# The maxima rows of the tiled attentions, issued by ScalarE instead of SyncE

## The chip, the cores and the metric

The kernel runs on the 8 cores of one Trainium2 chip. Its time is the device time, in microseconds, of the slowest core; the figure of a kernel is the median of its runs. The profile is one execution, seen on its slowest core.

## The reference

Four layers, each of the form `x = x + s * silu(f)`, where `s` is an attention and `f` a feed-forward block, both of the layer-normed x (2 batches, 1024 tokens, 128 features). What matters here are three of the four attentions:

- layer 0 (called a0): 16 heads of 8 features, causal within a window of 64 keys, both batches
- layer 1 (a1): 16 heads of 8 features made from latent projections, causal, one batch on a core
- layer 3 (a3): 16 heads of two halves of 4 features, not causal; the two softmaxes are subtracted. A core computes 256 queries

Each is `softmax(q k / sqrt(d) + mask) v`, then a projection. Between a0 and a1 lie two layers of a windowed attention with a feed-forward (f0), the feed-forward of layer 1 follows a1, and layer 2 has neither of these forms.

## The kernel before

Each core works through stages (`a0_prep`, `a0_post`, `f0_prep00`, ...), between which the compute engines meet at barriers. In the trace a0 lies at about 56 to 246 us, a1 at 760 to 965, a3 at 1157 to 1322.

A tiled attention works on *items*, one for a group of four heads of one batch: eight in a0, four each in a1 and a3. For each item there are two passes.

The first pass finds the maximum of each query's scores. PE writes scores into a ring of two PSUM tiles (`ring_use`), DVE reduces them (L1835 in a0, L1847 and L1841 in a1 and a3), and in the last use of the ring PE transposes the maxima of all queries into rows (L890). ScalarE copies the negated rows as bf16 (`high`, L1462), DVE computes what bf16 left over (`low`, L1867). These two parts are the *maxima rows*. They are then sent by DMA into two extra partitions of the query tile `B.Q` (`max_rows`, L623 in a0 and L627 in a1 and a3): four transfers an item, of 4 KB each in a0 and a1 and of 2 KB in a3.

The second pass computes the logits transposed, keys by queries, with the maxima already subtracted, since the key tile has ones in the two extra partitions. PE writes packs of 512 columns into three PSUM banks in turn (L867 to L875 in a0, L933 in a1 and a3), ScalarE takes the exponential of each (L1492), and PE weighs the values (`weigh`, L961 or L970). An item has 8 packs in a0, 40 in a1 and 32 in a3. The first pack of an item waits for its maxima rows:

```python
if q == 0 and j == 0:
    pe.wait_ge(*e["rows"]((i + 1) * 16 * 2 * a.chunks))
```

The first pass of item i+1 is interleaved with the second pass of item i by a list written ahead (`sent`); `high_after` gives the exponential n behind which ScalarE does `high(i)`: 4, 12, 20, ... 44 and 50 in a0 (item i starts at pack 8i), 30, 70 and 108 in a1, 20, 52 and 82 in a3.

The sums of the exponentials come out as extra rows of the weighed values (`take`, L1475 copies them out of PSUM). To divide by them, SyncE gathers these rows into a tile (`gather`, L640), DVE takes the reciprocal (`inverted`, L1816), SyncE writes it to DRAM (`write_back`, L646) and reads it back over 32 partitions each (`spread_out`, L654, 512 KB in a0), and POOL in a0 and a3, DVE in a1, multiplies (`even`, L738). `spread_out(s)` waits for the multiply of s-1, as there is one tile for it. The last step of each batch is divided in another way; a0's output projection of the second half of the tokens (L1006) waits for the last multiply. In DVE's program `inverted(s)` of a0 stands behind the maxima of use 3 of item s+3, and so ahead of all later maxima.

All DMAs are issued by SyncE, in one order. For a0 and item i that is: the maxima rows of i; then, from i=3 on, write_back of step i-3; from i=2 on, gather of step i-2; for i=1 to 4 the fill of query and key tiles for item i+3 (`fill`, L610, four transfers of 192 KB, waiting until the sums of item i-1 are done: four slots); at i=2 the weights of the next stage (`meanwhile`, some 4 MB); then spread_out of i-3. Before item 0's loop stand the spills of the projected queries and keys to DRAM and the first fills; at i=0, behind the rows, fills 2 and 3 and the spill of the second batch. In a1 and a3 the order is the same with three slots: fill(3) at i=1, gathers from i=2, one write_back and spread_out at i=3, the rest behind the loop.

On ScalarE the order in the second pass is: wait for the logits of pack n, exponential n, then `high` if n is in `high_after`, then in a1 copies for the next stage's lists, then `take`.

Of the kernel before, what the change touches and what calls it, by code (L numbers as in the profile page):

```python
# [242 lines left out]
def build(nc, w, out):  # L243
    with ExitStack() as ctx:
# [111 lines left out]
        c = Carver()  # L356
# [3 lines left out]
        c = Carver(c.at)  # L360
# [211 lines left out]
        def _(sp):  # L572
# [6 lines left out]
            def attention(a, e, B, meanwhile=()):  # L579
# [31 lines left out]
                              .then_inc(e["kq"][s % a.slots].sem, 16)  # L611


                def max_rows(i):
                    s, qbs = a.items[i]
                    sp.wait_ge(*e["maxed"](a.turned(i)))
                    t = slice(qbs[0] * a.block, (qbs[-1] + 1) * a.block)
                    step, n = a.max_row(1) - a.max_row(0), a.tall * a.tiles
                    for k, part in enumerate((B.hi, B.lo)):
                        row = a.max_row(0) + k  # L620
                        if a.window:
                            for r in range(a.tiles):
                                sp.dma_start(B.Q[row + r * step:row + r * step + 1, s % a.slots, :, t], part[r * n:(r + 1) * n, i % 2, :]) \  # L623
                                  .then_inc(e["rows"].sem, 16)
                            continue
                        for c in range(a.chunks):
                            sp.dma_start(B.Q[row:row + (a.tiles - 1) * step + 1:step, s % a.slots, c, t], part[c * n:(c + 1) * n, i % 2, :]) \  # L627
                              .then_inc(e["rows"].sem, 16)

                spill(0, 0, 1)  # L630
                sp.wait_ge(*e["parts"](16 * 6))
                sp.wait_ge(*e["zeroed"](1 + a.window))
# [30 lines left out]
                if a.batches == 1:  # L663
                    fill(2)
                for i in range(len(a.items)):
                    max_rows(i)
                    if i == 0 and a.batches > 1:
                        fill(2)
                        spill(1, 0, 4)
                        fill(3)  # L670
                    done = a.after_rows.get(i - 1)
                    if done is not None:
                        write_back(done)
                    if i in a.after_rows:
                        gather(a.after_rows[i])
                    s, qbs = a.items[i]
                    if qbs[0] == 0 and s >= 1 and s + a.slots - 1 < a.steps:
                        fill(s + a.slots - 1)
                    if i == 2:
                        for group in meanwhile:  # L680
                            fetch(group)
                    if done is not None:
                        spread_out(done)
# [682 lines left out]
        def _(act):  # L1366
# [72 lines left out]
            def tiled(a, e, B, after_values=None, after_maxima=None, first_lists=None, softened=None):  # L1439
                similar_at, parts_at = list_times(a) if first_lists else ({}, ())  # L1440
                soft = {parts_at[j * PARTS + 7]: j for j in range(PAIRS) if j * PARTS + 7 < len(parts_at)}

                for b in range(a.batches):
                    act.wait_ge(*e["vmm"](b + 1))
                    if b == 0:
                        act.wait_ge(*e["zeroed"](1 + a.window))
                    both = psum[:, (4 + 2 * b) * BL:(6 + 2 * b) * BL].rearrange("p (t g j e) -> p g t j e", t=QT, g=4, j=4)
                    for g in range(4):
                        act.activation(B.V[:, b, g].rearrange("p t (j n) -> p t j n", j=4)[:, :, :, 0:8], both[:, g], ACT.Copy) \
                           .then_inc(e["vset"].sem, 1)  # L1450

                if after_values:
                    after_values()


                def high(i):
                    r = a.order[i, a.ring - 1]
                    n = a.tall * a.heads
                    act.wait_ge(*e["scored"](r + 1))
                    if i >= 2:  # L1460
                        act.wait_ge(*e["rows"]((i - 1) * 16 * 2 * a.chunks))
                    act.activation(B.hi[0:n, i % 2, :], score_ring[r % 2][0:n, 0:P], ACT.Copy, scale=-1.0).then_inc(e["high"].sem, 1)  # L1462


                def take(i, q):
                    s, qbs = a.items[i]
                    b, g = divmod(s, 4)
                    half, qb, segs, first, last = a.quads[qbs][q]
                    f = i * a.fills + sum(x[4] for x in a.quads[qbs][:q])
                    act.wait_ge(*e["summed"](i * a.packs + q + 1))  # L1470
                    if a.batches > 1 and f == 0:
                        act.wait_ge(*e["parts"](16 * 6 * 2))
                        act.wait_ge(*e["other_parts"](16 * 6))
                    t = slice(b * a.queries + qb * a.block, b * a.queries + (qb + 1) * a.block)
                    act.activation(B.o[:, half, g, t], bank[a.sum_banks[f % len(a.sum_banks)]][:, 0:a.block], ACT.Copy).then_inc(e["taken"].sem, 1)  # L1475

                high(0)
                if after_maxima:
                    after_maxima()
                if a.batches == 1:  # L1480
                    act.wait_ge(*e["parts"](16 * 6 * 2))
                for i in range(len(a.items)):
                    quads = a.quads[a.items[i][1]]
                    for q in range(a.packs):
                        cols = BL if a.window else sum(x[2] - x[1] for x in quads[q][2])
                        quad = i * a.packs + q
                        for j in range(a.perbank):
                            n = quad * a.perbank + j
                            act.wait_ge(*e["logits"](n + 1))
                            if n >= 8:  # L1490
                                act.wait_ge(*e["summed"]((n - 8) // a.perbank + 1))
                            act.activation(B.PT[:, n % 8, 0:cols], bank[a.logit_banks[n % len(a.logit_banks)]][:, 0:cols], ACT.Exp, scale=a.scale) \  # L1492
                               .then_inc(e["probs"].sem, 1)
                            if n in a.high_after:
                                high(a.high_after[n])
                            if n - 1 in similar_at:
                                first_lists(similar_at[n - 1])
                            if n in soft:
                                softened(soft[n])
                            if j == a.perbank - 1 and quad:  # L1500
                                last = divmod(quad - 1, a.packs)
                                if a.quads[a.items[last[0]][1]][last[1]][4]:
                                    take(*last)
                take(len(a.items) - 1, a.packs - 1)
# [1072 lines left out]
```

## Time and profile before

| | |
|---|---|
| median of 3 runs | 1334.19 us (1332.82 to 1337.3) |
| the profiled execution | 1331.88 us |
| its span on the slowest core (core 6) | 1330.2 us |
| spans of the 8 cores | 1318.7 to 1330.2 us |
| mean granted TensorE clock, core 6 | 0.836 |
| PE busy | 978.9 us, 74% |
| DVE busy | 758.5 us, 57% |
| ACT busy | 578.5 us, 43% |
| POOL busy | 240.3 us, 18% |
| DMA, mean | 56 GB/s, 74.37 MB |

The busy shares are means over stages with different limits. PE is TensorE, ACT is ScalarE, SP (or SPq, its sequencer) is SyncE. Issuing a DMA is not counted as busy. The clock is the share of full speed that TensorE was granted; 1.00 is 2.4 GHz and 0.50 is 1.2 GHz. Times inside the execution count from the start of the span.

### The profile page before, as it was taken

To read this page: it belongs to the slowest core of one execution; us is meant where nothing else is said; L and a number is where in the kernel's file an instruction comes from. 1 tells how busy PE (TensorE), PEld (TensorE's weight loads), DVE (VectorE), ACT (ScalarE), POOL (GpSimd) and SP (SyncE) were. 2 spreads that over 40 slices of the span, in tenths; PEclk is the share of its full clock that TensorE was granted. 3 is DMA by queue.
4 is the path that set the end of the run, shared out by engine and by line. 5 is a ranking of instruction groups with operands and counts; after the bars stand their busy time and mean duration, and the time that the engine had idled before them with its cause. 6 is when DMAs were issued, how large, how long until landed. Compare 5 with 4: busy or idle time off the path is not lost.

```text
span 1330.2 us, 23351 instructions; the slowest of 8 cores (1318.7 to 1330.2 us)
## 1 busy us (share of the span) xinstructions
PE 978.9 (74%) x9198; PEld 525.0 (39%) x9198; DVE 758.5 (57%) x1509; ACT 578.5 (43%) x1384; POOL 240.3 (18%) x254
## 2 busy tenths in 40 slices
PE   5565775876967897787687667997895447596996
PEld 2333442335435333543533244332245334272343
DVE  2732221575674458557644655876669991456751
ACT  3323332356455335645633412675540002343685
POOL 2100011550540027036002001223200004000001
PEclk9768778888988898898898775999885557796998
DMA  3566311151151005205240070100000004120000
GB/s 99 136 153 162 67 56 51 30 123 37 40 123 49 0 29 120 65 18 121 50 154 0 1 168 0 25 3 25 27 1 2 1 1 142 27 81 1 17 11 21
DMA packets 45597, 74.37 MB, mean 56 GB/s; under 512 B 13743, under 2 KB 18008, under 8 KB 44720
## 3 DMA queue, kind: packets, MB, share of 16 engines
q1 hardware_dynamic: 45488, 72.88, 21.4%
q8 instruction: 73, 1.20, 0.4%
q14 instruction: 36, 0.29, 0.1%
HBM read 36.06 MB, written 11.72 MB: 36 GB/s over the span
## 4 chain that ended last, share of the span: by engine, by line
PE 43%; DVE 20%; SPq 14%; DMA 9%; ACT 7%; issue 6%; POOL 1%; PEld 0%; PEldq 0%; ACTq 0%; DVEq 0%
SPq L709 9%; DMA arena<-arena 5%; PE psum L970 4%; PE psum L933 4%; DMA arena<-dens 3%; PE psum L900 3%; DVE m_part L1847 3%; DVE arena L1994 2%; PE psum L1107 2%; PE psum L790 2%; PE psum L805 2%; PE psum L1123 2%; PE psum L1125 2%; PE psum L1131 2%; PE psum L773 2%
## 5 line engine op out<-in xcount | busy, mean ns | idle before, releaser
L1492 ACT ACTIVATE arena<-psum 128x512 f32<-128x512 f32 (+1 forms) x352 | 187.7, 582 | 165.8 <-PE psum L875 89.6
L1847 DVE TENSOR_REDUCE m_part<-psum 128x2 f32<-128x1024 f32 (+1 forms) x128 | 146.8, 1185 | 43.3 <-PE psum L900 30.1
L2434 POOL TENSOR_TENSOR arena<-arena 128x512 f32<-128x512 f32 x64 | 108.0, 1703 | 257.6 <-DVE arena L1994 257.2
L933 PE MATMUL psum<-arena 128*128 128x256 bf16 (+2 forms) x448 | 95.7, 313 | 18.5 <-ACT arena L1492 8.5
L1428 ACT ACTIVATE arena<-psum,arena 128x128 f32<-128x128 f32 x256 | 91.2, 430 | 27.0 <-DVE arena L1800 27.0
L1994 DVE SCALAR_TENSOR_TENSOR arena<-psum,arena 128x512 f32<-128x512 f32 x128 | 86.9, 744 | 14.2 <-ACT arena L1576 11.6
L773 PE MATMUL psum<-arena 64*64 64x128 f32 x1024 | 47.7, 339 | 53.7 <-DMA arena<-arena 30.3
L970 PE MATMUL psum<-arena 128*32 128x256 f32 (+3 forms) x896 | 76.7, 448 | 4.5 <-POOL arena L2409 3.6
L738 POOL TENSOR_TENSOR arena<-arena 128x1024 f32<-128x1024 f32 (+1 forms) x13 | 20.7, 1601 | 326.5 <-DMA arena<-dens 326.5
L1797 DVE TENSOR_REDUCE arena<-psum 128x8 f32<-128x1024 f32 x32 | 39.2, 1224 | 64.3 <-PE psum L777 63.8
L900 PE MATMUL psum<-arena 24*128 24x512 bf16 (+4 forms) x320 | 59.1, 386 | 13.6 <-DVE m_part L1847 6.1
L2409 POOL TENSOR_SCALAR_AFFINE_SELECT arena<-arena 128x128 f32<-128x128 f32 x128 | 36.4, 309 | 176.7 <-ACT arena L1492 176.6
L933 PEld LDWEIGHTS psum<-arena 128*128 128x128 bf16 x448 | 33.5, 99 | 86.8 <-ACT arena L1492 48.2
L1428 ACT ACTIVATION_READ_ACCUMULATOR arena<-psum,arena 128x1 f32 x256 | 67.5, 270 | 0.0
L1094 PE MATMUL psum<-hT,arena 128*128 128x512 f32 x128 | 60.5, 595 | 6.6 <-DVE hT L1942 5.0
L773 PEld LDWEIGHTS psum<-arena 64*64 64x64 f32 x1024 | 37.8, 170 | 64.6 <-issue 35.0
L1253 PE MATMUL psum<-arena 128*128 128x16 bf16 x1536 | 41.2, 172 | 28.6 <-issue 27.8
L1835 DVE TENSOR_REDUCE m_all<-psum 128x8 f32<-128x1024 f32 x32 | 38.8, 1218 | 37.5 <-PE psum L856 25.1
L1576 ACT ACTIVATE arena<-psum 128x1024 f32<-128x1024 f32 x32 | 32.8, 1024 | 51.9 <-PE psum L1094 51.9
L1253 PEld LDWEIGHTS psum<-arena 128*128 128x128 bf16 x1536 | 40.8, 101 | 31.9 <-issue 31.8
L1976 DVE SCALAR_TENSOR_TENSOR arena<-arena 128x1024 f32<-128x1024 f32 x32 | 49.4, 1545 | 4.6 <-POOL arena L2434 4.6
L790 PE MATMUL psum<-w_ident,arena 128*128 128x128 f32 x256 | 39.3, 304 | 13.2 <-DVE arena L1784 8.7
(284 smaller groups left out, 1886.0 us busy)
## 6 DMA issues: line engine op xcount, KB each, us to landing
arena<-arena SPq DMA_DIRECT2D x256, 64.0 KB, 2.0
arena<-parts SPq DMA_DIRECT2D x48, 192.0 KB, 8.2
arena<-arena SPq DMA_DIRECT2D x60, 128.0 KB, 2.4
arena<-dens SPq DMA_DIRECT2D x10, 512.0 KB
arena<-in_f_w SPq DMA_DIRECT2D x2, 2048.0 KB
parts<-arena SPq DMA_DIRECT2D x5, 576.0 KB, 4.2
arena<-in_f_tab SPq DMA_DIRECT2D x1, 2048.0 KB
parts<-arena SPq DMA_DIRECT2D x10, 192.0 KB, 4.0
```

The costliest lines, as they stand in the source:

```text
L709: sp.dma_start((BF.Q, BF.K)[x][row:row + 32, 2 * four + h // 2, blk(n)], staged[32 * h:32 * h + 32, i % 4, half, :]) \
L773: pe.matmul(dst[HALF * h:HALF * h + HALF, r * BL + g * P:r * BL + (g + 1) * P].rearrange("p (k x) -> p k x", k=2), BF.Q[rows, g, u * P + H ...
L790: mm = pe.transpose(bank[4 + r][:, g * P:(g + 1) * P], BF.P[:, u % 4, r, g, :], R["ident"][:, :])
L900: mm = pe.matmul(dst[:, at:at + x1 - x0], B.Q[a.key_rows(h, False), slot, c, qt * P:(qt + 1) * P], keys_of(h, False, slot, c, slice(x0, x1 ...
L933: mm = pe.matmul(dst[:, at:at + q1 - q0], keys_of(r, True, slot, c, slice(kt * P, (kt + 1) * P)), B.Q[a.key_rows(r, True), slot, c, base + ...
L970: mm = pe.matmul(dst[r, q0:q1], B.V[:, b, g, kt, r], p, start=first and k == 0, stop=last and k == len(segs) - 1, skip_group_check=True)
L1253: mm = pe.matmul(bank[2 * v + q][:, at_s * 2 * KEY_LOW:(at_s + 1) * 2 * KEY_LOW], onea[:, v, t, :, e], onew[:, x, v, t, :, e], start=(x == ...
L1428: act.activation(BF.P[:, u % 4, r, g, :], score_ring[u % 2][:, r * BL + g * P:r * BL + (g + 1) * P], ACT.Exp, bias=BF.low[:, u, r, g:g + 1 ...
L1492: act.activation(B.PT[:, n % 8, 0:cols], bank[a.logit_banks[n % len(a.logit_banks)]][:, 0:cols], ACT.Exp, scale=a.scale) \
L1847: dve.tensor_reduce(row[:, h0:h1 + 1:h1 - h0], score_ring[r % 2].rearrange("p (r x) -> p r x", r=2)[:, :, 0:x1 - x0], AX_X, ALU.max).then_ ...
L1994: dve.scalar_tensor_tensor(out=into, in0=bank[2 * (i % 2) + half], scalar=V[:, 2 * x + half:2 * x + half + 1], in1=table, op0=ALU.mult, op ...
L2434: pool.tensor_tensor(by_cos[:, i % 2, half], by_cos[:, i % 2, half], by_sin[:, i % 2, half], op).then_inc(e["sum"].sem, 1)
```

## The change

`max_rows` moves from SyncE's program to ScalarE's, with the same transfers and semaphores. ScalarE sends the rows of item 0 right behind `high(0)`, and those of item i behind the exponential that follows the one with `high(i)`: 5, 13, 21, ... 45 and 51 in a0, 31, 71 and 109 in a1, 21, 53 and 83 in a3. It waits there until DVE's `low(i)` is done. SyncE keeps all other transfers in their order; in a0 it keeps the one wait for item 0's maxima ahead of fill(2) and the second batch's spill.

```diff
@@ SyncE, attention(a, e, B)
-                def max_rows(i):
-                    s, qbs = a.items[i]
-                    sp.wait_ge(*e["maxed"](a.turned(i)))
-                    t = slice(qbs[0] * a.block, (qbs[-1] + 1) * a.block)
-                    step, n = a.max_row(1) - a.max_row(0), a.tall * a.tiles
-                    for k, part in enumerate((B.hi, B.lo)):
-                        row = a.max_row(0) + k
-                        if a.window:
-                            for r in range(a.tiles):
-                                sp.dma_start(B.Q[row + r * step:row + r * step + 1, s % a.slots, :, t], part[r * n:(r + 1) * n, i % 2, :]) \
-                                  .then_inc(e["rows"].sem, 16)
-                            continue
-                        for c in range(a.chunks):
-                            sp.dma_start(B.Q[row:row + (a.tiles - 1) * step + 1:step, s % a.slots, c, t], part[c * n:(c + 1) * n, i % 2, :]) \
-                              .then_inc(e["rows"].sem, 16)
...
                 for i in range(len(a.items)):
-                    max_rows(i)
                     if i == 0 and a.batches > 1:
+                        sp.wait_ge(*e["maxed"](a.turned(0)))
                         fill(2)
                         spill(1, 0, 4)
                         fill(3)
@@ ScalarE, tiled(a, e, B, ...)
+                def max_rows(i):
+                    s, qbs = a.items[i]
+                    act.wait_ge(*e["maxed"](a.turned(i)))
...
+                                act.dma_start(B.Q[row + r * step:row + r * step + 1, s % a.slots, :, t], part[r * n:(r + 1) * n, i % 2, :]) \
+                                  .then_inc(e["rows"].sem, 16)
...
                 high(0)
+                max_rows(0)
                 if after_maxima:
                     after_maxima()
...
                             if n in a.high_after:
                                 high(a.high_after[n])
+                            if n - 1 in a.high_after:
+                                max_rows(a.high_after[n - 1])
                             if n - 1 in similar_at:
                                 first_lists(similar_at[n - 1])
```


## Rows read from the trace of the kernel before

**Rows 1.** The page's third part: DMA queue, kind: packets, MB, share of 16 engines

```profile
q1 hardware_dynamic: 45488, 72.88, 21.4%
```

**Rows 2.** Busy time of each engine in four stretches of a0, clock, DMA

```profile
56.00:250.00 194.00, 127.24 (x2335) 73.56 (x2335) 51.45 (x58) 54.94 (x107) 23.55 (x11) 0.77 0.37 96
95.00:101.00 6.00, 6.00 (x106) 4.02 (x110) 1.23 (x1) 1.79 (x3) 0.00 (x0) 0.50 0.00 0
111.00:120.00 9.00, 9.00 (x276) 5.82 (x271) 3.86 (x4) 4.69 (x9) 0.00 (x0) 1.00 0.36 85
121.00:134.00 13.00, 0.00 (x0) 0.00 (x0) 1.01 (x1) 0.12 (x1) 0.00 (x0) 0.60 0.92 284
```

**Rows 3.** Waits of 56 to 250 us: who for whom, total, times, longest

```profile
PE psum L867 <- DMA arena<-arena: 41.5, 8, 14.2
```

**Rows 4.** PE's timeline in a0: start, us, what, idle time before and its releaser

```profile
94.99 0.29 PE L867 MATMUL psum<-w_masks,w_identb 128*128 128x128 bf16 x1 [4.96 <-DMA arena<-arena]
110.38 0.23 PE L867 MATMUL psum<-w_masks,w_identb 128*128 128x128 bf16 x1 [1.60 <-DMA arena<-arena]
...
134.99 0.29 PE L867 MATMUL psum<-w_masks,w_identb 128*128 128x128 bf16 x1 [14.24 <-DMA arena<-arena]
...
154.62 0.29 PE L867 MATMUL psum<-w_masks,w_identb 128*128 128x128 bf16 x1 [6.88 <-DMA arena<-arena]
```

**Rows 5.** SyncE's DMA issues in a0, in order of time

```profile
114.17 3.17 SPq L610 DMA_DIRECT2D arena<-parts  x4
...
122.09 3.10 SPq L623 DMA_DIRECT2D arena<-arena  x4
...
141.17 1.76 SPq L610 DMA_DIRECT2D arena<-parts  x4
142.97 0.57 SPq L654 DMA_DIRECT2D arena<-dens  x1
143.85 2.47 SPq L623 DMA_DIRECT2D arena<-arena  x4
...
163.01 0.57 SPq L654 DMA_DIRECT2D arena<-dens  x1
...
177.08 0.58 SPq L654 DMA_DIRECT2D arena<-dens  x1
...
189.95 0.57 SPq L654 DMA_DIRECT2D arena<-dens  x1
...
224.72 0.53 SPq L654 DMA_DIRECT2D arena<-dens  x1
```

**Rows 6.** PE's timeline at the end of a0, the second projection

```profile
235.34 9.20 PE L1006 MATMUL psum<-arena 128*128 128x512 f32 x16 [17.01 <-POOL arena L738]
```

**Rows 7.** Line L709, the moves between tiles: duration of an issue in ns, landing

```profile
L709 SPq DMA_DIRECT2D arena<-arena x256: 511/591/1943, 256.7 to 642.7; - x128
DMA to landing us min/median/max: 1.9/2.0/3.5
```

**Rows 8.** DVE's timeline beside the weights' transfers

```profile
135.21 0.55 DVE L1816 RECIPROCAL arena<-arena 64x64 f32<-64x64 f32 x1 [13.19 <-DMA dens<-arena]
```

**Rows 9.** POOL's timeline, the first multiply by spread denominators

```profile
154.00 2.35 POOL L738 TENSOR_TENSOR arena<-arena 128x1024 f32<-128x1024 f32 x1 [84.97 <-DMA arena<-dens]
```

**Rows 10.** Timeline of a1 around item 2's rows

```profile
879.34 2.37 ACT L1492 ACTIVATE arena<-psum 128x512 f32<-128x512 f32 x4 [0.54 <-PE psum L933]
881.99 0.12 PEld L933 LDWEIGHTS psum<-arena 128*128 128x128 bf16 x2 [0.84 <-ACT arena L1492]
```

**Rows 11.** Timeline of a3 around item 3's rows

```profile
1284.44 2.30 SPq L627 DMA_DIRECT2D arena<-arena  x4
1285.18 3.76 ACT L1492 ACTIVATE arena<-psum 128x512 f32<-128x512 f32 x7
```

**Rows 12.** DVE's timeline in a1

```profile
894.18 0.53 DVE L1816 RECIPROCAL arena<-arena 64x64 f32<-64x64 f32 x1
...
919.15 3.02 DVE L738 TENSOR_TENSOR arena<-arena 128x1024 f32<-128x1024 f32 x1 [3.39 <-DMA arena<-dens]
```

More of the change, by code:

```diff
@@ L1453, in tiled @@
                     after_values()
+                def max_rows(i):
+                    s, qbs = a.items[i]
+                    act.wait_ge(*e["maxed"](a.turned(i)))
+                    t = slice(qbs[0] * a.block, (qbs[-1] + 1) * a.block)
+                    step, n = a.max_row(1) - a.max_row(0), a.tall * a.tiles
+                    for k, part in enumerate((B.hi, B.lo)):
+                        row = a.max_row(0) + k
+                        if a.window:
+                            for r in range(a.tiles):
+                                act.dma_start(B.Q[row + r * step:row + r * step + 1, s % a.slots, :, t], part[r * n:(r + 1) * n, i % 2, :]) \
+                                  .then_inc(e["rows"].sem, 16)
+                            continue
+                        for c in range(a.chunks):
+                            act.dma_start(B.Q[row:row + (a.tiles - 1) * step + 1:step, s % a.slots, c, t], part[c * n:(c + 1) * n, i % 2, :]) \
+                              .then_inc(e["rows"].sem, 16)
                 def high(i):
```

## Prediction

> **What bounds the kernel now.** I read the queues first: all transfers of the program that instructions issue are on one queue [rows 1], SyncE's. Then the stretches: in the first tiled attention (a0, 56 to 250 us) PE is busy 127 of 194 us, so something else sets the pace there [rows 2]. The waits of that stretch name it: PE stands 41.5 us before L867, the first matmul of a pack's logits, eight times, for a transfer between arena tiles, and these are the maxima rows [rows 3]. The PE timeline gives the single waits, of which the reader should see the pattern: 4.96, 1.60, 14.24 and 6.88 us before items 1 to 4 [rows 4]; the other four of the eight come to 13.8 us together. SyncE's timeline tells why. The rows of item 3 are issued at 122.09, behind a fill (114.17) and the weights; from 121 to 134 the DMA engines are 0.92 busy at 284 GB/s [rows 2], and the rows are usable only at 134.99. The rows of item 4 are issued at 143.85, within 3 us of a fill (141.17) and a spread (142.97) and behind both, and are usable at 154.62 [rows 4, 5].
>
> The stage does not end on these waits, though. It ends on a chain that SyncE walks once per step: spread_out, a multiply on POOL, the next spread_out. Its seven spreads are issued from 142.97 to 224.72 [rows 5], and PE's second projection waits 17.01 us for the last multiply and starts at 235.34 [rows 6]. So what the change is worth in a0 is how much earlier spread 0 starts, and what the rounds lose.
>
> **What is removed and moved.** SyncE loses 64 issues (32 in a0, 16 each in a1 and a3) and fifteen of its sixteen waits for maxima; ScalarE gains the 64 issues and sixteen waits. No byte changes, and no work of PE, DVE or POOL.
>
> **Step 1, landing.** The trace has no transfer issued by ScalarE, so the landing is bounded. Below: 2.0 us, the median of the 64 KB tile moves at L709 that meet little traffic [rows 7]. Above: as now, 134.99 less the end of the issues of item 3's rows (122.09 + 3.10), some 10 us [rows 4, 5]. I take 2.5 us, near the lower end, because the backlog stands in SyncE's queue and the rows would have one of their own; they are 16 KB an item (four transfers of 4 KB), against some 4 MB of weights.
>
> The Trainium skill (DMA: Bandwidth & Descriptors, Queues, rings and completion order) says that SP and ACT each own a ring on every DMA engine and that an engine alternates between its rings packet by packet. By that rule the landing stays near the lower end. No run here shows it yet.
>
> **Step 2, up to the weights (a0).** Item 1: the wait of 4.96 us falls to about 1, since ScalarE issues one exponential (0.6 us) later than SyncE did. After its long wait item 1 ran at a granted clock of 0.50 (1.2 GHz) from 95 to 101, item 2 after a short one at 1.00 (2.4 GHz) from 111 to 120 [rows 2]; item 1 took 13.8 us (94.99 to 110.38 less 1.60), item 2 took 10.4 (110.38 to 134.99 less 14.24) [rows 4]. So 4.0 and 3.5 us are won, 7.5 in all. Item 2's rows met little: nothing is won there. The fill at 114.17, which waits for a sum of item 1, goes to 106.7, and the weights behind it. They hold the queue until DVE gets its gathered denominators at 135.21, after 13.19 us of waiting [rows 8], 21 us after that fill; now until 127.6.
>
> **Step 3, where the stall goes.** Item 3 no longer waits for the weights; DVE does. Its reciprocal (L1816) sits in program order ahead of the later maxima and needs a gather that SyncE has behind the weights. PE can run about five packs of item 3 and then stands until about 128. The reward is that item 2's second sum, which releases the fill of 141.17, comes early, at about 119. Spread 0 then waits only for its own denominators, behind the weights: 127.6 instead of 142.97 [rows 5], 15.4 us earlier.
>
> **Step 4, the rounds.** Spread 0 to spread 1 took 20.0 us (142.97 to 163.01) because the fill between them waited for item 3's sum, which waited for late rows. The spread with a fill beside it reaches POOL 11.0 us after its issue, and POOL multiplies 2.35 us [rows 5, 9]: 13.4, and with item 3's sum at about 141 and the fill's issue I take 15.6; 4.4 us are won. Spread 1 to 2 stays at 14.1. Spread 2 to 3 was 12.9 (177.08 to 189.95): SyncE stood at the wait for item 6's maxima with the write-back behind it; 11.6 without, the mean of the three rounds from 189.95 to 224.72; 1.3 won. The last rounds stay. Sum: 15.4 + 4.4 + 1.3 = 21.1; I take 20, leaving 1 us for rows that lie among other packets.
>
> **Step 5, ScalarE's issues in a0.** Four issues took SyncE 2.5 us for item 4 (143.85) [rows 5]. On ScalarE they stand in front of the next exponential, 0.6 us of them beside the one that still runs. What hides them is that PE has up to three packs of logits ahead, and then waits for the rows anyway; without that cover they would cost 1.9 us an item.
>
> **Step 6, a1.** Here rows are seldom waited for and PE follows ScalarE closely: four exponentials run end to end from 879.34 in 2.37 us, and the next weight load waits 0.84 us for them [rows 10]. SyncE needs 2.1 to 2.3 us for four issues, as in a3 [rows 11]; of that 0.6 passes while the exponential ahead of them still runs, so 1.5 us reach PE, in items 1 and 2 (the first item has nothing behind it): +3.0. Bounds: 0, if the issue runs beside queued exponentials, and 7.2, if each issue costs the 1.943 us that is the longest at L709 [rows 7]. For item 3 there is a gain: DVE waits 3.39 us at 919.15 for spread 0, whose write-back stood in SyncE behind that item's rows. The reciprocal that it waits for is done at 894.7, so spread 0 lands by about 905 and that wait goes [rows 12]; the lists DVE does ahead of it come 1.3 us later, as ScalarE copies them. Won: 2.1. Sum for a1: +0.9.
>
> **Step 7, a3.** The chain runs PE to ScalarE to PE; after item 3's rows seven exponentials run end to end (1285.18, 3.76 us), beside SyncE's four issues of 2.30 us [rows 11]. 1.5 for items 1 and 2 and 1.75 for item 3: +4.75. Its early spreads gain nothing, since the end waits for the last pack.
>
> **Sum.** -20 + 0.9 + 4.75 = -14.35 on the profiled 1331.88: 1317.5. The median of the runs is 2.3 above that execution, so 1320 is forecast for it, 1.1% down.
>
> **Rivals.** *No overtaking.* ScalarE's rows queue behind SyncE's bytes on the engines all the same. The one queue of the profile can't refute it; the engines were 0.92 busy just then [rows 2]. Items 1 to 4 keep their waits, the weights their time; only spread 3 comes 1.6 us earlier, and a1 and a3 lose 5.65: +4.0, 1338, slower, at the edge of what can be told. It decides from landings of 8 us and more. The Trainium skill (DMA: Bandwidth & Descriptors, Issuing engines are not separate DMA queues) speaks for this one: transfers of all issuers run on the same 16 engines and interleave, and a second issuer saves only issue time. By that sentence the sum would be this rival's. No run here bears on it yet.
>
> *Half the gain.* Rows land after 4 to 6 us, or the fills and the weights crowd the earlier spreads: spread 0 comes 10 instead of 15.4 us earlier and round 0 wins nothing, a0 -11, net -5.4: 1329.
>
> *Dear issues.* An issue costs ScalarE over 1.0 us instead of 0.55. Six items times 3.3 us then pay back the 20; at 1.4 us each (5.0 an item after the 0.6) they cost 30, a1's 2.1 is lost, net +10: 1344. For it: the longest L709 issue; against it: its median of 591 ns [rows 7].
>
> **Chances.** A difference under 0.3% (4 us) can't be told from none. Forecast 0.64, all of it faster. Half the gain 0.14: 0.10 faster, 0.04 the same. No overtaking 0.14: 0.06 the same, 0.08 slower. Dear issues 0.08: 0.01, 0.02 and 0.05. Together faster 0.75, same 0.12, slower 0.13. The forecast's own range is 1310 to 1328: a0 from -24 (spread rounds also shrink) to -14, a1 and a3 from -2 to +9. For 8 in 10 I reach to 1308 and up to 1334, which leaves out most of no overtaking and of dear issues.
>
> **What would show it.** A second queue with 64 issues on ScalarE; rows landing about 2.5 us after their last issue; waits at L867 of some 10 instead of 41.5 us in all; a DVE wait at L1816 of about 15 us beside the weights; the first spread near 128 and the second projection near 215; in a1 no wait before DVE's first multiply; in a1 and a3 gaps of 1.5 us on ScalarE behind each item's rows. If the L867 waits stay over 30 us, step 1 is wrong; if they go and the projection stays after 225, steps 3 and 4 are.

## The result, and the profile after

The changed kernel takes 1322.76 us (median of 13 runs, 1310.33 to 1374.8); the kernel before, run beside it, 1335.71 (13 runs, 1329.76 to 1365.94). The ratio is 0.9889, 95% interval 0.9858 to 0.992: faster by 1.1%, where 1320 (1.1% down) was forecast. Its profiled execution took 1322.06 us, with a span of 1320.3 on core 4, the slowest.

The first thing to do with such a result is to cut the span at marks that both kernels have, on every core, because the sum alone hides what was won and paid. Medians over the eight cores of one execution each, in us:

| stretch | before | after | forecast of the change |
|---|---|---|---|
| start to a0's second projection | 231.5 | 215.3 | -20 |
| from there to the copy of a1's values | 537.7 | 537.7 | 0 |
| from there to a1's projection | 182.4 | 179.5 | +0.9 |
| from there to the copy of a3's values | 204.4 | 205.3 | 0 |
| from there to the end (a3) | 169.2 | 172.4 | +4.75 |

So -16.2 in a0, -2.9 in a1, +0.9 behind it and +3.2 in a3 come to -15.0, where the sum of the forecast was -14.35. That the total came out so close is luck: a0 fell 3.8 us short of its term, and a1 made up the same 3.8 by a sign that was wrong. On the slowest cores the end is later still: in a3 cores 4 to 6 take 175.8 to 176.0 us, where the other five take 172.4 (below).

Some executions are slower, with part of the cores at a lower granted clock (in a0 0.81 over a stretch where the others show 1.00); the ratios leave them out, and the single cores read for a0 are not among those.

The page shows the second queue (packets, MB, share of the engines):

```profile
q1 hardware_dynamic: 43984, 72.65, 21.4%
...
q10 hardware_dynamic: 1504, 0.23, 0.1%
```

The rows of before are from core 6, so here too core 6 is read for a0. PE's waits from 56 to 250 us (total, times, longest) answer to [rows 3] and [rows 6]:

```profile
PE psum L851 <- DMA arena<-arena: 25.6, 7, 7.6
PE psum L990 <- POOL arena L722: 9.1, 1, 9.1
```

41.5 us of waiting for rows became 25.6, and the 17.0 us for the last multiply became 9.1. PE's timeline shows which items still wait (start, length, idle time before); it answers to [rows 4]:

```profile
77.07 0.27 PE L851 MATMUL psum<-w_masks,w_identb 128*128 128x128 bf16 x1 [7.60 <-DMA arena<-arena]
...
105.36 0.23 PE L851 MATMUL psum<-w_masks,w_identb 128*128 128x128 bf16 x1 [1.44 <-DMA arena<-arena]
...
122.83 0.29 PE L851 MATMUL psum<-w_masks,w_identb 128*128 128x128 bf16 x1 [5.61 <-DMA arena<-arena]
...
141.10 0.29 PE L851 MATMUL psum<-w_masks,w_identb 128*128 128x128 bf16 x1 [4.53 <-DMA arena<-arena]
```

Item 3 waits 5.6 instead of 14.2 us, item 4 4.5 instead of 6.9, item 1 not at all on this core; and from 95 to 101 us PE runs at the upper clock, not at half of it as in [rows 2] (us, busy time of PE, PEld, DVE, ACT and POOL, granted clock, DMA share, GB/s):

```profile
95.00:101.00 6.00, 6.00 (x162) 3.81 (x156) 2.49 (x3) 3.49 (x7) 0.00 (x0) 1.00 0.45 91
```

But item 0, of which the prediction did not speak, waits 7.6 instead of 4.4. ScalarE's issues of items 0, 1 and 3, four each, and SyncE's issues of the fills and spreads (L610, L638) answer to [rows 5]:

```profile
70.11 2.59 ACTq L1449 DMA_DIRECT2D arena<-arena  x4
89.90 2.45 ACTq L1449 DMA_DIRECT2D arena<-arena  x4
...
113.40 2.49 ACTq L1449 DMA_DIRECT2D arena<-arena  x4
```

```profile
110.66 2.77 SPq L610 DMA_DIRECT2D arena<-parts  x4
...
129.39 1.75 SPq L610 DMA_DIRECT2D arena<-parts  x4
131.19 0.55 SPq L638 DMA_DIRECT2D arena<-dens  x1
...
149.50 0.54 SPq L638 DMA_DIRECT2D arena<-dens  x1
...
163.27 0.54 SPq L638 DMA_DIRECT2D arena<-dens  x1
...
174.21 0.53 SPq L638 DMA_DIRECT2D arena<-dens  x1
...
205.45 0.53 SPq L638 DMA_DIRECT2D arena<-dens  x1
```

The fill ahead of the weights went from 114.17 to 110.66, spread 0 from 142.97 to 131.19, the last spread from 224.72 to 205.45, and the projection to 215.33. DVE's low part of item 3 in the kernel before and in the changed one, and its reciprocal, which answers to [rows 8]:

```profile
116.56 0.28 DVE L1867 SCALAR_TENSOR_TENSOR arena<-psum,arena 32x128 bf16<-32x128 f32 x1 [2.75 <-ACT arena L1462]
```

```profile
113.03 0.28 DVE L1871 SCALAR_TENSOR_TENSOR arena<-psum,arena 32x128 bf16<-32x128 f32 x1 [3.81 <-ACT arena L1463]
...
129.36 0.55 DVE L1820 RECIPROCAL arena<-arena 64x64 f32<-64x64 f32 x1 [10.88 <-DMA dens<-arena]
```

From these the journey of item 3's rows can be split. Before: ready at 116.84, the last issue done at 125.19, used at 134.99: 8.35 us to get out, 9.8 to land. After: ready at 113.31, out at 115.89, used at 122.83: 2.6 and 6.9. Of the 8.6 us that were won 5.8 are issue, because SyncE first issued the weights (117.4 to 122.1), and 2.9 are landing. The landing of this item does not show what a queue of its own is worth, though: before, all the weights stood ahead of the rows, and now the rows leave while SyncE issues them (113.5 to 118.6). Item 5 can be compared, whose rows leave 2.7 to 3.4 us behind a fill and 0.8 to 1.6 us behind a spread in both kernels: before, they landed 6.9 to 8.1 us after their last issue (all cores but core 5, whose clock was held down), and now 4.8 to 6.5, some 2 us earlier.

### The profile page after: what moved, and what is told of

It is laid out like the page before. It is cut to its first block, busy times and chain, and to the rows that moved or that the text cites. A ratio compares the mean times of both kernels' runs of the same rounds, so it can differ in the third digit from the quotient of the medians.

```text
span 1320.3 us, 23338 instructions; the slowest of 8 cores (1300.6 to 1320.3 us)
## 1 busy us (share of the span) xinstructions
PE 985.5 (75%) x9185; PEld 528.8 (40%) x9198; DVE 757.4 (57%) x1509; ACT 577.4 (44%) x1384; POOL 240.4 (18%) x254
## 4 chain that ended last, share of the span: by engine, by line
PE 43%; DVE 18%; SPq 14%; DMA 10%; ACT 7%; issue 5%; ACTq 2%; POOL 1%; PEld 0%; PEldq 0%; DVEq 0%
SPq L693 10%; DMA arena<-dens 5%; PE psum L954 4%; PE psum L917 4%; PE psum L884 3%; DMA arena<-arena 3%; DVE m_part L1851 2%; PE psum L1091 2%; PE psum L774 2%; PE psum L789 2%; DVE arena L1998 2%; PE psum L1107 2%; PE psum L1115 2%; PE psum L1109 2%; PE psum L757 2%
## 5 line engine op out<-in xcount | busy, mean ns | idle before, releaser
L917 PE MATMUL psum<-arena 128*128 128x256 bf16 (+3 forms) x435 | 92.7, 311 | 12.7 <-ACT arena L1494 6.5
L2413 POOL TENSOR_SCALAR_AFFINE_SELECT arena<-arena 128x128 f32<-128x128 f32 x128 | 36.5, 312 | 172.6 <-ACT arena L1494 172.4
L1237 PE MATMUL psum<-arena 128*128 128x16 bf16 x1536 | 41.5, 172 | 28.5 <-issue 27.6
```

The costliest lines, as they stand in the source:

```text
L917: mm = pe.matmul(dst[:, at:at + q1 - q0], keys_of(r, True, slot, c, slice(kt * P, (kt + 1) * P)), B.Q[a.key_rows(r, True), slot, c, base + ...
L1237: mm = pe.matmul(bank[2 * v + q][:, at_s * 2 * KEY_LOW:(at_s + 1) * 2 * KEY_LOW], onea[:, v, t, :, e], onew[:, x, v, t, :, e], start=(x == ...
```

## The experiments

Times below are ratios to the kernel before, run on the same chip in the same rounds. For a0 the three marks that matter are spread 0, the last spread, and the projection (medians over the eight cores of the profiled execution, us):

| kernel | spread 0 | last spread | projection |
|---|---|---|---|
| before | 142.3 | 221.0 | 231.5 |
| changed | 131.4 | 204.9 | 215.3 |
| changed, profiled a second time | 129.6 | 204.8 | 214.7 |
| rows of a0 alone on ScalarE | 129.8 | 203.7 | 214.0 |
| before, weights behind the last spread | 130.1 | 209.9 | 226.3 |
| before, weights once it has landed | 130.9 | 209.0 | 219.3 |
| before, item 0's rows alone on ScalarE | 138.8 | 219.7 | 230.9 |
| rows of a0 but item 0 and of a1 on ScalarE | 133.1 | 207.6 | 218.1 |
| rows of a0 and a1 on ScalarE, weights once landed | 126.8 | 199.9 | 210.2 |

Two kernels further down leave a0 as it was before (a3 alone, and a3 halved); there spread 0 came at 143.6 and 143.0 and the projection at 234.2 and 233.2. So these marks move by up to 3 us from one execution to the next, and smaller differences in the table say nothing.

**One attention at a time.** Three kernels send the rows of a0, of a3, and of a0 and a1 from ScalarE; the others stay on SyncE:

```diff
                 for i in range(len(a.items)):
+                    if a.name not in ('a0',):        # ('a3',) and ('a0', 'a1') in the other two
+                        max_rows(i)                  # SyncE's, as before
...
-                            if n - 1 in a.high_after:
+                            if a.name in ('a0',) and n - 1 in a.high_after:
                                 max_rows(a.high_after[n - 1])
```

a0 alone:

> ScalarE sends the rows of a0 alone; a1 and a3 are those of before. Stage by stage (medians over the cores) the changed kernel gained 16.2 us up to a0's second projection, gained 2.9 in a1 and lost 3.2 to 6.8 in a3. Theory (the stages add up, and the price in a3 is that of ScalarE's issues there): a0 at 215 us, a1 at 182.4 and a3 at 169.2 as before, so about 16 us under the kernel before, 1319 to 1321, ratio 0.988, and about as fast as the whole change. Rival (the loss in a3 comes from how the two batches of cores or the clock fell in that execution, not from the issues): a3 is 172 to 176 here too, and the kernel gains only 10 to 13 us.

Measured: 0.9889 (0.9845 to 0.9932), the projection at 214.0, a1 at 183.5 and a3 at 169.4 us. The stages add up: this is as fast as the whole change, since what it leaves out, 2.9 us won in a1 and 3.2 paid in a3, nearly cancels.

a3 alone:

> ScalarE sends the rows of a3 alone. Theory: all stages up to a3 as before, a3 at 172 on some cores and 176 on others instead of 169.2, so 3 to 7 us slower than before, 1339 to 1343, ratio 1.002 to 1.005; my step 7 had +4.75. Rival (the loss is not from the issues): no change within 1 us, and a3 at 169.

Measured: 1.0043 (1.0019 to 1.0068), a3 at 172.7 us in the median, 172.2 to 176.6. The rival is out: the price in a3 is real, and it comes with the rows' move.

a0 and a1:

> ScalarE sends the rows of a0 and a1, SyncE those of a3. Theory: a0 -16.2, a1 -2.9, a3 nothing: 19 us under the kernel before, about 1316, and 3 to 7 us under the whole change. Rival (what a1 shows is a shift that the next stage takes back, since the stretch from a1's projection to a3 grew by 0.9): 16 us under the kernel before, as with a0 alone.

Measured: 0.9866 (0.9827 to 0.9905); a0 215.3, a1 179.2, a3 170.2 us. a1's gain holds (the medians of the seven profiled executions with its rows on SyncE are 182.4 to 183.6 us, those of the six with them on ScalarE 179.2 to 181.6). Whether it reaches the end is not settled by the times: their intervals overlap with those of a0 alone.

**What a3 pays.** The high parts of items 0 to 3 (one row each on ScalarE) follow each other after 29.84, 23.65 and 22.01 us on core 0 with SyncE's rows (the kernel with rows of a0 and a1 on ScalarE), and the span ends 46.4 us behind the last; in the changed kernel, core 0 too, it is 29.83, 24.14, 22.49 and 49.1. So items 1 and 2 pay 0.5 us each and item 3 pays 2.7. ScalarE's timeline behind item 3's high part in the changed kernel (core 0) shows why:

```profile
1265.27 0.60 ACT L1494 ACTIVATE arena<-psum 128x512 f32<-128x512 f32 x1 [0.32 <-PE psum L917]
1265.29 2.29 ACTq L1453 DMA_DIRECT2D arena<-arena  x4
1267.63 0.38 ACT L1476 ACTIVATE arena<-psum 128x256 f32<-128x256 f32 x1 [1.76 <-issue]
1267.91 3.75 ACT L1494 ACTIVATE arena<-psum 128x512 f32<-128x512 f32 x7
```

The issues begin 0.02 us behind the start of the exponential, so the first of them lies beside it; then ScalarE stands 1.76 us, and here the copy of a finished sum (L1476) stands behind them, for whose bank PE waits 1.8 us. Up to the last exponential that makes 1.9 us (27.2 us behind the high part with SyncE's rows, 29.0 here). The other 0.8 us come behind it and are not explained. What a longer block costs, the next run shows; each row transfer of a3 is cut in two:

```diff
                         for c in range(a.chunks):
-                            act.dma_start(B.Q[row:row + (a.tiles - 1) * step + 1:step, s % a.slots, c, t], part[c * n:(c + 1) * n, i % 2, :])
+                            for x in range(2):
+                                first = row + x * k * step      # k = a.tiles // 2, m = n // 2
+                                act.dma_start(B.Q[first:first + (k - 1) * step + 1:step, s % a.slots, c, t], part[c * n + x * m:c * n + (x + 1) * m, i % 2, :])
```

> Rows of a3 alone on ScalarE, each transfer cut in two (eight issues an item instead of four, the same bytes). In a3 only items 2 and 3 and the end were longer: 0.5, 0.5 and 2.7 us. Theory (ScalarE is blocked while it issues, 0.57 us each, and PE has slack for only part of it): another 2.3 us reach PE at each of three items, less nothing as the slack is used up: a3 at 179 to 180 us instead of 172.7. Rival (the time is that of the rows' landing): a3 stays within 1 us of 172.7.

Measured: a3 takes 185.2 us on the best core and 189.4 in the median, 12.5 and 16.7 more than the median with four issues; the one run took 1363.82 us, beside 1340.54 for the kernel before. The rival is out, and the theory had half the size. ScalarE behind item 1's high part (core 0):

```profile
1238.14 4.35 ACTq L1475 DMA_DIRECT2D arena<-arena  x8
1242.59 2.76 ACT L1517 ACTIVATE arena<-psum 128x512 f32<-128x512 f32 x5 [4.32 <-DVE m_part L1874]
```

It stands 4.32 us, where with four issues it stood 2.22: 2.1 more. Items 1 to 3 pay 3.6, 3.5 and 3.6 us more (24.13, 22.50 and 48.97 us became 27.71, 26.03 and 52.6): more than the block grew. The windows of that stretch (columns as above) say where the rest comes from; first with four issues (core 0), then with eight, on core 0, the best, and on core 7:

```profile
1234.00:1243.00 9.00, 8.28 (x82) 3.17 (x83) 7.38 (x8) 5.62 (x12) 0.00 (x0) 1.00 0.01 3
```

```profile
1238.00:1247.00 9.00, 6.44 (x50) 2.02 (x50) 4.82 (x5) 2.94 (x6) 0.00 (x0) 0.81 0.01 3
```

```profile
1250.00:1259.00 9.00, 6.31 (x49) 2.04 (x50) 4.90 (x5) 3.01 (x6) 0.00 (x0) 0.77 0.01 3
1259.00:1280.00 21.00, 20.50 (x177) 7.72 (x175) 14.41 (x13) 14.22 (x28) 0.00 (x0) 0.86 0.09 25
```

With eight issues PE runs dry: on core 0 it does nothing from 1241 to 1243. Behind that its granted clock falls, which stays at 1.00 with four issues. The 0.81, 0.77 and 0.86 are means of two levels: on core 0 PE works at 0.50 (1.2 GHz) from about 1243.5 to 1247, on core 7 from about 1255 to 1265, and then at 1.00 again. An estimate from these figures for core 0: 2.1 us of longer block and half of the 3.5 us at half the clock come to 3.9, near the 3.6 measured. On cores 1, 2, 6 and 7 item 1's mean clock is lower (0.83 instead of 0.94), and it takes 30.3 to 30.4 us instead of 27.7. So on core 0 the first 2.2 us of a block cost 0.5 and the next 2.1 cost 3.5. That packs of logits which PE had ahead hid the first part is the likely reason; no run shows it apart.

**Are the weights the backlog?** The kernel before, all rows on SyncE, with the weights taken out from between item 2's fill and spread:

```diff
-                    if i == 2:
-                        for group in meanwhile:
-                            fetch(group)
...
                     if i + 1 >= len(a.items):
                         write_back(s)
                         spread_out(s)
+                for group in meanwhile:
+                    fetch(group)
```

> The kernel before, all rows on SyncE's queue, but the weights that SyncE fetches in a0 after item 1 are issued behind the last spread instead. Theory (the rows were late because of the bytes ahead of them in their own queue, above all the weights): the wait of 14.2 us before item 3 falls to that of the other items (about 5) and the reciprocal's wait of 13.2 goes; spread 0 comes about 15 us earlier than 142.97; item 1's wait of 4.96 stays; the projection comes 10 to 18 us earlier, the kernel is 10 to 15 us faster, if the weights that now come at about 225 to 240 us are not needed before 250. Rival (what counts is that SyncE no longer stands in waits for maxima, its program order): the waits before items 1 to 4 keep most of their 27 us, the projection stays after 228, gain under 4 us.

Measured: 0.9923 (0.9895 to 0.9952). Spread 0 came at 130.1, as early as with the change, and item 3's wait fell to 1.4 to 2.1 us. But the projection came at 226.3, only 5 us earlier: rounds 0 and 2 kept their length, and the weights went beside the last spread. SyncE's last spread and POOL's multiply of it on core 4:

```profile
208.82 0.53 SPq L654 DMA_DIRECT2D arena<-dens  x1
209.39 0.48 SPq L576 DMA_DIRECT2D arena<-in_f_qk  x1
```

```profile
220.61 2.34 POOL L739 TENSOR_TENSOR arena<-arena 128x1024 f32<-128x1024 f32 x1 [11.92 <-DMA arena<-dens]
```

The multiply starts 11.8 us behind its spread. So the weights were let go only when the spread had landed:

```diff
+                if meanwhile:
+                    sp.wait_ge(*po["back"](16 * a.halves * (a.steps - 1)))
                 for group in meanwhile:
                     fetch(group)
```

> The kernel before, all rows on SyncE's queue; the weights fetched in a0 are issued behind the last spread and only once that spread has landed. Theory (the earlier run lost 4 to 6 us at the end since the weights lay beside the last spread: 14 to 17 us from it to the projection instead of 10): spread 0 at 130 as there, the last spread at 210, the projection at 220, 11 us before that of before, and the kernel 10 us faster, ratio 0.992. That is two thirds of what the change wins in a0, without a second queue; the rest (rounds 0 and 2, where SyncE stands at the wait for maxima with a spread behind it) needs the rows to leave SyncE. Rival (the second queue is what counts): the gain stays under 6 us.

Measured: 0.9901 (0.9869 to 0.9933), the projection at 219.3. Core 3, SyncE and POOL:

```profile
206.23 0.53 SPq L654 DMA_DIRECT2D arena<-dens  x1
214.19 0.36 SPq L576 DMA_DIRECT2D arena<-in_f_qk  x1
```

```profile
214.24 2.34 POOL L741 TENSOR_TENSOR arena<-arena 128x1024 f32<-128x1024 f32 x1 [8.11 <-DMA arena<-dens]
```

Now it is 8.0 us. The next stage is not late for it (537.8 us from the projection, 537.7 before). Without any second queue this is about the gain of the change. It moves spread 0 by 11 us, as the change does, but leaves the six rounds at 78 us; only with the rows off SyncE are they 73.5.

**Item 0 and item 1.** Item 0's rows of a0 were given back to SyncE, those of a0's other items and of a1 left on ScalarE:

```diff
-                    if a.name not in ('a0', 'a1'):
+                    if a.name not in ('a0', 'a1') or i == 0 and a.name in ('a0',):
                         max_rows(i)
```

> As the run with the rows of a0 and a1 on ScalarE, but the rows of a0's item 0 go back to SyncE, ahead of a fill and a spill. Theory (on their own queue they leave at the same moment as that fill and lie among its packets, which is why the wait before item 0 grew from 4.4 to 7.5 us): the wait is 4.4 us again, the following fills, the weights and spread 0 come 3 us earlier than there (129 instead of 131.6), the projection near 212, and the kernel 3 us faster. Rival (the stage is bound elsewhere by then, at the gather behind the weights): the wait falls, and the projection stays at 215.

Measured: 0.9897 (0.9852 to 0.9943), the projection at 218.1. The wait fell and the projection did not come earlier, as the rival had it. PE on core 0, and its window:

```profile
74.43 0.27 PE L869 MATMUL psum<-w_masks,w_identb 128*128 128x128 bf16 x1 [4.44 <-DMA arena<-arena]
95.30 0.29 PE L869 MATMUL psum<-w_masks,w_identb 128*128 128x128 bf16 x1 [4.36 <-DMA arena<-arena]
```

```profile
96.00:104.00 8.00, 8.00 (x142) 5.03 (x143) 1.23 (x1) 2.85 (x5) 0.00 (x0) 0.51 0.14 36
```

Item 0 has its 3 us back, but item 1, whose rows ScalarE sends, waits 4.36 us, nearly as before (3.7 to 4.8 over the cores, 3.9 to 6.2 before), and PE then runs at 1.2 GHz. So item 1's gain is not that of the second queue. The reverse, item 0 alone on ScalarE:

```diff
-                    if a.name not in ('a0',):
+                    if i or a.name not in ('a0',):
                         max_rows(i)
...
-                            if a.name in ('a0',) and n - 1 in a.high_after:
-                                max_rows(a.high_after[n - 1])
```

> The kernel before with one item's rows moved: those of a0's item 0 on ScalarE, all others on SyncE. Theory (item 1's shorter wait in the changed kernel is not due to its own rows' queue but to SyncE, which spares four issues and sends the spill and the fill about 4 us earlier, so that they have drained when item 1's rows leave): item 0 waits 7.5 instead of 4.4 us, item 1 0.5 to 2.5 instead of 5 to 6 although its rows are SyncE's, the granted clock stays at the upper level from 96 to 104 us, and the fill ahead of the weights comes 3 us earlier than 114; items 3 to 5 keep their waits of 13, 7 and 7 us. Rival (own queue): item 1 waits 5 us or more.

Measured: one run, 1338.42 us beside 1336.93 for the kernel before. Item 1 did what the theory had. PE on core 6, and its window:

```profile
77.02 0.27 PE L869 MATMUL psum<-w_masks,w_identb 128*128 128x128 bf16 x1 [8.00 <-DMA arena<-arena]
93.65 0.23 PE L869 MATMUL psum<-w_masks,w_identb 128*128 128x128 bf16 x1 [0.90 <-DMA arena<-arena]
...
132.49 0.29 PE L869 MATMUL psum<-w_masks,w_identb 128*128 128x128 bf16 x1 [13.48 <-DMA arena<-arena]
```

```profile
96.00:104.00 8.00, 8.00 (x242) 4.85 (x241) 3.71 (x4) 4.20 (x9) 0.00 (x0) 1.00 0.56 105
```

Item 1's rows are SyncE's here and wait 0.9 us, and PE stays at the upper clock. SyncE sends the spill 2.6 us earlier on this core (71.73 instead of 74.33) and the fill behind it 3.5 (76.97 instead of 80.42). The theory had them drained when item 1's rows leave, at 87.75; they are not, for the DMA engines are 0.95 to 0.98 busy until 90. Item 0 also starts 3.5 us later (77.02 instead of 73.48), and with it item 1's rows leave 2.0 us later. Whether the earlier transfers or the later rows shorten the wait was not told apart. Item 3 waits 13.5 us as ever, and the projection stays at 230.9, though spread 0 comes 3.5 us earlier.

**Both causes away.** First with item 0's rows on SyncE, which brought back the detour just shown:

> Both: rows of a0 (but item 0) and a1 on ScalarE, and the weights once the last spread has landed. Theory (weights and rows are two causes of one wait, and once both are gone spread 0 is set by PE's items alone): no wait of DVE's reciprocal for the gather, spread 0 at about 121, projection near 206 (25 us before that of before), a1 3 us shorter, the kernel some 27 us faster, ratio 0.98. Rival (sub-additive: the chain of spread, multiply and next spread, or the fills beside them, take the place): spread 0 not before 127, projection after 211, no faster than with the rows alone.

Measured: 0.9845 (0.9791 to 0.9899). Cores 2 and 3 have spread 0 at 130.8 and 127.4 and the projection at 217.6 and 212.7: the rival in the marks, but read from two cores. Then with item 0's rows on ScalarE as well; the edit is that of the kernel with a0 and a1 on ScalarE and the last one on the weights together:

> Rows of a0 (item 0's too) and of a1 on ScalarE, those of a3 on SyncE, and the weights of a0 once the last spread has landed: the earlier run of both without its detour, since with item 0's rows on SyncE item 1 waited 4.4 us again and PE's granted clock fell to 0.5 behind that wait. Theory (the weights and the rows' own queue are two causes, and the earlier run was held back by item 1): item 1's wait is 0.5 to 2.5 us, item 3's 1.5, the reciprocal does not wait, spread 0 at 122 to 124, the projection at 207, the kernel 27 us under the kernel before, ratio 0.980. Rival (both remove the same wait, so the second adds nothing): spread 0 at 128, projection at 212 to 214, ratio 0.985, as for the rows of a0 and a1 alone.

Measured: 0.9827 (0.9794 to 0.9861), 1313.35 us. Core 6, PE before items 1 and 3, and SyncE's spread 0:

```profile
94.89 0.23 PE L870 MATMUL psum<-w_masks,w_identb 128*128 128x128 bf16 x1 [0.25 <-DMA arena<-arena]
...
120.30 0.23 PE L870 MATMUL psum<-w_masks,w_identb 128*128 128x128 bf16 x1 [1.34 <-DMA arena<-arena]
```

```profile
127.48 0.59 SPq L654 DMA_DIRECT2D arena<-dens  x1
```

The waits are gone as expected, and DVE's reciprocal no longer waits for a transfer; but spread 0 comes at 126.8 and the projection at 210.2, between the two forecasts. The two causes overlap: alone the weights bring spread 0 forward by 11 us and the rows by 11, together by 15.5. The changed kernel beside it:

> The changed kernel again, beside the version above on the same chip. Theory: ratio 0.989 as measured, and 5 to 12 us slower than the version above, of which 3 to 4 us are a3's issues and the rest the weights.

Measured: 0.9912 (0.9874 to 0.995), 13.0 us behind the version with both, whose interval lies below this one. Part of that is a3, where the rows are SyncE's again in the version with both (168.8 us, here 174.1), part is a0 (210.2, here 214.7). Beside the kernel with the rows of a0 and a1 on ScalarE and the weights where they were (0.9827 to 0.9905) the intervals overlap: what holding the weights back adds to the rows' move shows in the marks of a0 and not in the time.

## Why the prediction was right

The time was right, and the mechanism held in its outline: rows stood behind the weights in SyncE's queue, the reward came through an earlier spread 0, and a3 paid. Steps 2, 3 and 6 each have a link that the runs do not bear out, and the sum is closer than they are, by the luck told above.

- **Step 1, landing, mis-sized.** 2.5 us were taken; in the changed kernel item 3's rows needed 5.7 to 6.9 us from their last issue to their use, those of items 4 and 5 4.5 to 6.5, those of item 0, beside a fill, 3.8 to 4.4. Before it was 8.7 to 9.9, 6.9 to 9.5 and 1.2 to 1.3. Only where SyncE's queue carried little, as for items 2 and 6, was it mostly near the value taken, and there it was so before too. So PE's waits at L867 fell to 25.6 us and not to some 10, though under the 30 that would have called the step wrong. The rival *half the gain* had the right landing (4 to 6 us) and, with spread 0 10 us earlier, nearly the right mark (10.8 measured); what it missed are the rounds, which shrank by 5.3 us, and a1. Of the 8.6 us that item 3 won 5.8 came from the earlier issue, which the prediction did not count apart. The two sentences of the Trainium skill that were set against each other (DMA: Bandwidth & Descriptors, Queues, rings and completion order, and Issuing engines are not separate DMA queues) both hold here in part: on a queue of their own the rows of item 5 landed some 2 us of 7.5 earlier, and were not taken out of the traffic.
- **Step 2, failed in its cause and by half in its size.** Item 1's wait went and its clock stayed up, but the runs with item 0 alone on ScalarE and with item 0 alone left on SyncE show that this comes with item 0's move and not from a queue of item 1's own. The price stood beside it: item 0's rows lost their place ahead of a fill and wait 3.2 us longer. So on core 6 the fill went to 110.66, not to 106.7.
- **Step 3, right up to its last link.** Item 3 stopped waiting for the weights, the reciprocal did not: 10.9 us, where about 15 were expected. Spread 0 came 11.8 us earlier on core 6 (10.8 in the median) instead of 15.4. The step had item 2's second sum at about 119 and spread 0 waiting for its own denominators alone. But PE makes that sum within item 3, and item 3 began only at 122.83. Core 6, PE weighing item 2's last values, before and after:

```profile
139.57 1.53 PE L961 MATMUL psum<-arena 128*16 128x64 f32 x64
```

```profile
127.42 1.91 PE L945 MATMUL psum<-arena 128*16 128x64 f32 x64
```

  It ends at 141.10 and at 129.33; the fill that waits for it starts within 0.1 us (141.17, 129.39), and spread 0 within 0.1 us of that fill's end. On all cores spread 0 comes 8.0 to 8.6 us after item 3's start, in both kernels. So it came earlier by what item 3 came earlier (12.2 us on core 6), and the stall of PE until about 128 that the step foresaw did not occur. The write-back of its denominators had landed by 129.36, when the reciprocal that waits for it starts, so the two paths nearly tie after the change. This is also why the weights' and the rows' move do not add up: in the medians item 3 starts at 133.9 before, at 123 with either of them and at 119 with both.
- **Step 4, right in sum, wrong in parts.** In the medians round 0 fell from 19.9 to 18.0 us (4.4 forecast, 1.9 measured), round 1 stayed, round 2 fell from 13.4 to 11.0 (1.3 forecast, 2.5 measured), and the other three lost 0.8 together. With the weights away and the rows on SyncE the rounds keep their length, so it is the rows' move that shortens them. The traces tell in which way. Round 0 goes with item 4: spread 1 follows that item's start after 8.4 us on core 6 before and after, and item 4 waits less for its rows (6.9, then 4.5). In round 2 it is SyncE's wait for maxima, as forecast: on core 6 the write-back for spread 3 went out at 187.01, behind item 6's rows and 9.9 us after spread 2, and now leaves at 163.85, 0.6 us after it.
- **Step 5, right but for one item.** In a0 the waits of PE for ScalarE are those of before (1.2 and 0.7 us) and one of 1.7 to 1.9 us more, in item 7, where a sum's copy stands behind the issues at 176.86; the end of the stage, which waits for the last multiply, does not feel it.
- **Step 6, wrong in sign.** The items pay 0.65 us each instead of 1.5 (the high parts follow after 29.0 instead of 28.3 to 28.4 us), 2.0 in all up to item 3, and the reward behind it is 4.0 us on the four cores read, not 2.1. The write-back that stood behind item 3's rows (909.73 in the trace before) leaves right behind its reciprocal, and the multiply no longer waits, as forecast; core 6, SyncE and DVE, answering to [rows 12]:

```profile
876.43 0.53 SPq L630 DMA_DIRECT2D dens<-arena  x1
...
878.22 0.53 SPq L638 DMA_DIRECT2D arena<-dens  x1
```

```profile
897.36 1.21 DVE L722 TENSOR_TENSOR arena<-arena 128x1024 f32<-128x1024 f32 x1
```

  On top of the 3.39 us of waiting it takes 1.21 instead of 3.02 us itself, since it no longer meets a multiply on POOL (last section).
- **Step 7, right in size, wrong in place.** Forecast 1.5, 1.5 and 1.75; measured 0.5, 0.5 and 2.7. Most of what the slowest core lost beyond that (176.0) is a second thing: there item 0 took 32.2 instead of 29.8 us at a granted clock of 0.57 instead of 0.64, as it did on up to four of the eight cores of kernels with SyncE's rows in a3.

*No overtaking* is refuted by item 5's landing; item 3's alone would not do it. *Dear issues* is refuted at four issues an item, by the 0.56 to 0.66 us of most; the run with eight in a3 shows how soon issues get dear there.

## What to carry to other kernels

A small transfer that someone waits for should not be issued behind bulk that nobody waits for: moving the bulk was worth as much here as moving the small one. The two together brought a0's end forward by more than either, but by less than their sum. When a transfer moves to another engine, count separately how long it took to get issued and to land, and look at what the old engine now does earlier; here the whole gain of item 1 came with another item's move. An issue on a compute engine was cheap here while the engine that it feeds kept working (0.5 us an item) and dear once that engine ran dry and its clock fell (3.5 us more); so it pays in a stage that waits for transfers and costs in one that waits for that engine.

## What the runs showed of the hardware

With little in flight rows are used 1.2 us after the last of their four issues, on SyncE's queue (item 0 before) as on ScalarE's (item 1 after).

ScalarE's issue starts as soon as the exponential ahead of it has started (0.02 us behind it), so part of the block lies beside running work; four issues take 2.1 to 3.5 us on SyncE, and on ScalarE 2.25 to 2.7 in most items and up to 3.7 in a0 (item 5, at 150.51).

A multiply on DVE takes 2.5 times as long beside one on POOL. In the kernel before POOL's starts 0.02 us ahead of DVE's at 919.15, which then takes 3.02 us [rows 12]:

```profile
919.13 1.95 POOL L2383 TENSOR_TENSOR arena<-arena 128x1024 f32<-128x1024 f32 x1
```

That is POOL's 1.95 us and then about the 1.21 that it takes alone in the changed kernel. The Trainium skill (SBUF — State Buffer, SBUF: two separate sides) calls the port pair that the two share an exclusive lock, held for a whole instruction; this trace agrees, since 1.95 + 1.21 is within 0.15 us of 3.02.
